# Attention and FFN block on one core: the first batch's projections on full rows, weights split in pieces, and a skewed tail

**Profiler page.** The page is one execution under the profiler, slowest core; times in us unless marked ns, Lnnn a source line. Parts: engine busy times, 40 slices in busy tenths (PEclk is TensorE's granted clock), DMA queues, the critical chain, the costliest instruction groups (busy, mean ns, idle before and its releaser), DMA issues.

```text
span 2896.7 us, 57544 instructions
## 1 busy us (share of the span) xinstructions
PE 2715.2 (94%) x18176; PEld 1703.9 (59%) x18176; DVE 2133.4 (74%) x3452; ACT 1724.2 (60%) x3022; POOL 925.9 (32%) x1470
## 2 busy tenths in 40 slices
PE   5888888999999999999999999999999999999965
PEld 4444445666666666666656666666666666555464
DVE  3554545788888878887788888888887887777766
ACT  2555555666666666666566666666666666666511
POOL 1222222333333333333333333333333333333222
PEclk8888889999999999999999999999999999999976
DMA  8334345545554555456545554555456544443231
GB/s 206 105 88 119 95 105 149 149 131 158 160 149 133 155 163 151 133 150 166 143 123 162 159 148 133 155 162 147 134 156 162 156 128 134 137 125 109 81 122 45
DMA packets 410877, 397.20 MB, mean 137 GB/s; under 512 B 38880, under 2 KB 366688, under 8 KB 410464
## 3 DMA queue, kind: packets, MB, share of 16 engines
q1 hardware_dynamic: 334816, 351.76, 44.7%
q10 hardware_dynamic: 75776, 41.95, 4.8%
HBM read 141.97 MB, written 109.05 MB: 87 GB/s over the span
## 4 chain that ended last, share of the span: by engine, by line
PE 85%; DVE 5%; issue 4%; DMA 3%; POOL 1%; ACT 1%; SPq 1%; DVEq 0%; POOLq 0%; ACTq 0%
PE context L1134 32%; PE score L1124 25%; PE side L1101 16%; PE side L1070 6%; PE context L1070 4%; DVE neg_max L829 2%; DMA v_pair<-v_scr 1%; DMA v_scr<-v_out 1%; DVE c_out L788 1%; PE side L1076 1%; DVE stats L794 0%; PE context L1150 0%; DVE mix L873 0%; DVE att L800 0%; DMA xt<-xt 0%
## 5 line engine op out<-in xcount | busy, mean ns | idle before, releaser
L645 ACT ACTIVATE e_ring<-score,neg_max 128x1024 f32<-128x1024 f32 x1024 | 1137.0, 1112 | 814.8 <-DVE neg_max L829 813.8
L829 DVE TENSOR_REDUCE neg_max<-score 128x1 f32<-128x1024 f32 x1024 | 1219.7, 1213 | 406.8 <-PE score L1124 406.1
L1134 PE MATMUL context<-e_ring,v_scaled 128*64 128x512 f32 x4096 | 955.6, 609 | 34.9 <-POOL v_scaled L516 34.8
L1124 PE MATMUL score<-q,k_own 64*128 64x512 f32 x3072 | 841.8, 406 | 37.4 <-ACT e_ring L645 32.4
L1124 PE MATMUL score<-q,k_moved 64*128 64x512 f32 x3072 | 840.8, 406 | 2.1 <-ACT e_ring L645 0.5
L1124 PEld LDWEIGHTS score<-q,k_own 64*128 64x128 f32 x3072 | 544.3, 186 | 298.6 <-ACT e_ring L645 205.7
L1134 PEld LDWEIGHTS context<-e_ring,v_scaled 128*64 128x64 f32 x4096 | 276.0, 138 | 583.0 <-issue 524.0
L1124 PEld LDWEIGHTS score<-q,k_moved 64*128 64x128 f32 x3072 | 544.2, 186 | 71.4 <-ACT e_ring L645 12.9
L1101 PE MATMUL side<-xt,w 64*128 64x512 f32 x3072 | 536.4, 389 | 8.6 <-issue 6.1
L516 POOL TENSOR_TENSOR v_scaled<-v_pair,e_inv 128x128 f32<-128x128 f32 x512 | 201.7, 400 | 1008.0 <-DVE e_inv L833 943.5
L1101 PEld LDWEIGHTS side<-xt,w 64*128 64x128 f32 x3072 | 416.8, 185 | 66.3 <-issue 6.5
(11 more groups left out here) (131 smaller groups left out, 3088.8 us busy)
## 6 DMA issues: line engine op xcount, KB each, us to landing
k_moved<-k_own SPq DMA_DIRECT2D x256, 256.0 KB, 3.7
w<-w SPq DMA_DIRECT2D x128, 320.0 KB, 5.9
v_pair<-v_scr SPq DMA_DIRECT2D x64, 512.0 KB, 5.1
c_scr<-c_out ACTq DMA_DIRECT2D x64, 512.0 KB, 5.8
c_low_scr<-c_out SPq DMA_DIRECT2D x64, 512.0 KB, 5.3
c_in<-c_scr SPq DMA_DIRECT2D x60, 512.0 KB, 3.9
c_in<-c_low_scr SPq DMA_DIRECT2D x60, 512.0 KB, 4.8
v_scr<-v_out SPq DMA_DIRECT2D x112, 256.0 KB, 2.3
```

The source lines that it names most:

```text
L645: act.activation(e_ring[:, (2 * kt + h) % (2 * E_KEYS), :], score[h][:, :], ACT.Exp, bias=neg_max[:, kt % 2, h:h + 1], accum_out=e_sum[:, ...
L829: dve.reduce_max(neg_max[:, kt % 2, h:h + 1], score[h][:, :], AX.X, negate=True).then_inc(max_done, 1)
L1124: mm = pe.matmul(score[h][:, halves(c)], k[rows, kp, keys], q_tile(qp, par, c)[rows, :], start=term == 0, stop=term == 2)
L1134: mm = pe.matmul(context[head_rows(h), halves(c)], v_scaled[:, kt % E_KEYS, head_rows(h)], e_ring[:, (2 * kt + h) % (2 * E_KEYS), halves(c ...
```

**Starting point.**

| What | Value |
|---|---|
| Median of three runs | 2898.65 us |
| Profiled execution | 2898.91 us, span 2896.7 us |
| Granted clock of the tensor engine, mean | 0.964 |
| PE, DVE, ACT, POOL busy in the span | 2715.2, 2133.4, 1724.2, 925.9 us |
| PE busy in 20 to 40, 40 to 60, 60 to 80 us | 12.98, 15.14, 12.09 us, clock 0.79, 0.83, 0.74 |
| PE busy in 220 to 400 us (batch 0) | 152.17 of 180 us, clock 0.89 |
| PE busy in 800 to 2600 us | 1787.31 of 1800 us, clock 1.00 |
| PE, DVE, ACT, POOL busy in 2820 to 2840 us (the end rounds) | 14.28, 14.51, 3.51, 5.93 us, clock 0.60 |

**Reference program.**

```python
def attn(x):                       # per head h: q, k, v = x @ w.T + b
    scores = einsum('bhqp,bhkp->bhqk', q, k) / sqrt(64)
    attn = softmax(scores, axis=2)             # over the queries
    ctx = einsum('bhqk,bhkp->bqhp', attn, v)   # heads concatenated: 1024 wide
    return concat @ l_w.T + l_b                # 256 wide
def ffn(x):
    x_prev = x shifted by one token (zeros first)
    xr, xk = mu * x + (1 - mu) * x_prev        # one mu each
    return sigmoid(xr @ W_r) * (relu(xk @ W_k) ** 2 @ W_v)
x = x + layernorm(attn(layernorm(x)))
x = x + layernorm(ffn(layernorm(x)))
```

**Modification.** It touches three stretches.

- Head: x is split into `xt[:, 1]` with all 128 rows, and v, q and k of the first slot are projected with 128-row matmuls from it and from v weights held in `c_out` and `c_in`; a v tile is 12 matmuls of 128 rows in place of 24 of 64 rows, which ran two at a time. The first v pair is also written straight into `v_pair`. The exchanged copies of the v weights and of x are still made, by DMA during and after the head. The first q, k weights are loaded from the scalar queue at the start. The output and FFN weights are loaded and split in eight pieces, one in each slot of batch 0.
- Batch 0: q's last half runs beside k's last half, and v beside v in the third and fourth side stretches. Both `in_v` copies now come after the slot's last maximum, and both go through `v_out`. ScalarE's copy of the fourth q, k half moves ahead.
- Tail: `last_slot` is replaced by a loop over single steps of four tiles in a skewed order. Contexts and residuals are loaded ahead into idle buffers, the tile buffers lie in an eight-deep ring, two layernorm applications, the high splits and the last sum move from DVE to ACT and POOL, and the last pair's context is read from `c_out` directly.

The diff, cut:

```diff
 
-            return (context, score[1])[t % 2][:, halves(c)]
+            bank = (score[1], score[0], context, score[1], context, None, context, None)[t]
+            return side[c][:, :] if bank is None else bank[:, halves(c)]
 
         def first_v_out(t):
 
-            return e_ring[:, (4, 5, 0, 1)[t % 4], :]
...
+            return (n - first) * steps + step
+
+        def t_ring(n, part):
+            return e_ring[:, n % 8, bass.ts(part, D)]
+
+        def t_att_tile(n):
+            return t_ring(n, 0)
+
+        def t_x1_tile(n):
+            return x1[:, n % 2, :] if n < T_ATT else t_ring(n, 1)
...
                 load_x(0)
-                load_w(0, 0)
-                sp.dma_start(raw_wl, wl).then_inc(wl_dma, 16)
-                sp.dma_start(raw_ffn, ffn).then_inc(ffn_dma, 16)
-                for g in range(2):
+
+                def move_first(g):
                     sp.wait_ge(first_low, 4 * g + 4)
-                    split = first_split(4 * g)
-                    swap_rows(split[:, :, :, 1, :], split[:, :, :, 0, :], first_other_dma[g])
                     for other in range(2):
                         sp.dma_start(xt[head_rows(g), 0, :, :, other, :].bitcast(F32),
-                                     split[head_rows(g ^ other), :, :, 0, :].bitcast(F32)).then_inc(first_xt_dma, 16)
-                    if g == 0:
-                        move_w(0)
-                load_w(1, 1)
-                for t in range(KT):
+                                     first_split(4 * g)[head_rows(g ^ other)].bitcast(F32)
+                                     ).then_inc(first_xt_dma, 16)
+
+                def store_first_v(t):
                     sp.wait_ge(first_out, 2 * t + 2)
                     sp.dma_start(v_scr[0, :, :, t, :].rearrange("g p c -> p g c"),
                                  first_v_out(t).rearrange("p (g c) -> p g c", c=P)
                                  ).then_inc(first_v_dma[t % 4], 16)
-                    if t == 4:
-                        move_k(0, 0, 0)
-                    if t == 5:
-                        move_k(0, 0, 1)
-                for d in first_v_dma:
-                    sp.wait_ge(d, 16 * KT // 4)
-                load_v(0, 0)
+
+                def move_wv(dst, part):
+                    for r in range(2):
+                        for other in range(2):
+                            sp.dma_start(dst[head_rows(r), :, other, :].bitcast(F32),
+                                         first_wv[part][head_rows(r ^ other), :, halves(r)].bitcast(F32)
+                                         ).then_inc(wv_rows_dma, 16)
+
+                move_first(0)
+                move_k(0, 0, 0)
+                move_first(1)
+                load_w(1, 1)
+                for p in range(2):
+                    load_weights(p)
+                sp.dma_start(l_bias[:, :], lb.partition_broadcast(P)).then_inc(bias_dma, 16)
+                sp.dma_start(mu_sb[:, :, :], mu).then_inc(bias_dma, 16)
+                for t in range(2):
+                    store_first_v(t)
+                move_wv(wv_hi, HI)
+                store_first_v(2)
+                move_k(0, 0, 1)
+                store_first_v(3)
+                move_wv(wv_lo, LO)
+                store_first_v(4)
                 move_w(1)
+                for t in range(5, KT):
+                    store_first_v(t)
                 move_xn(0, 0, 1, 0)
...
+                else:
+                    load_tail()
                 if s.w:
                     move_w(s.i + 2)
                 if s.xt:
...
+            def tail():
+                sp.wait_ge(att_done, T_OUT + 1)
+                load_tail_context(T_OUT + 6)
+                sp.wait_ge(att_done, T_OUT + 2)
+                load_tail_context(T_OUT + 7)
+                for n in range(T_FF, SLOTS):
+                    sp.wait_ge(t_out, n - T_FF + 1)
+                    reused = T_MIX <= n < T_MIX + 2
+                    sp.dma_start(out_tiles[n], t_ff_tile(n)
+                                 ).then_inc(reused_out_dma[n - T_MIX] if reused else out_dma, 16)
...
                 exps_ahead(s, 6)
+                if s.thin:
+                    full_qk(s.i + 1, (s.p + 1) % PAIRS, 3)
                 exps_ahead(s, 7)
-                if not s.thin:
+                if s.thin:
+                    high_qk(s.i + 1, 1 - s.par, 3)
+                else:
                     split_next(s, 3)
                 exps_ahead(s, 8)
+                if s.first:
+                    act.wait_ge(wv_rows_dma, 128)
                 keep_context(s.i)
-                store_context(s.i, s.b, s.p)
-                if s.thin:
-                    split_next(s, 3)
+                if s.more:
+                    store_context(s.i, s.b, s.p)
...
+            def tail():
+                for k in range(T_ATT, SLOTS + 3):
+                    if T_MIX <= k - 2 < SLOTS:
+                        tail_relu(k - 2)
+                        tail_exp(k - 2)
+                        tail_ka_high(k - 2)
+                    if k < SLOTS:
+                        tail_att_norm(k)
+                    if k - 1 < SLOTS:
+                        tail_mix_high(k - 1)
+                    if k < SLOTS:
+                        tail_keep_y(k)
+                    if T_FF <= k - 3 < SLOTS:
+                        tail_ff_norm(k - 3)
+
...
                 in_moments(0)
-                dve.wait_ge(bias_dma, 96)
-                for t in range(KT):
+                dve.wait_ge(v_bias_dma, 16)
+
+                def first_v_tile(t):
                     if t >= 4:
                         dve.wait_ge(first_v_dma[t % 4], 16 * (t // 4))
                     for c in range(2):
                         dve.wait_ge(first_v, 2 * t + c + 1)
                         dve.tensor_tensor(first_v_out(t)[:, halves(c)], first_bank(t, c),
                                           v_bias[:, halves(c)], ALU.add).then_inc(first_out, 1)
-                    if t == 4:
-                        dve.wait_ge(weights_high, 1)
-                        low(wl_lo[:, :, :], raw_wl, wl_hi[:, :, :])
-                    if t == 5:
-                        dve.wait_ge(weights_high, 2)
-                        low(ffn_lo[:, :, :, :].rearrange("p w c d -> p w (c d)"), raw_ffn,
-                            ffn_hi[:, :, :, :].rearrange("p w c d -> p w (c d)")).then_inc(weights_split, 1)
+                        if c == 0:
+                            dve.tensor_tensor(v_pair[:, 0, t, :], first_bank(t, 0)[:, 0:P],
+                                              v_bias[:, 0:P], ALU.add).then_inc(first_pair, 1)
+
+                first_v_tile(0)
+                first_v_tile(1)
                 in_norm(0)
-                in_split(0)
-                for kt in range(2):
-                    for h in range(2):
-                        maximum(0, kt, h)
-                    inverse(0, kt)
+                first_v_tile(2)
+                in_split(0, FIRST_AT_XN)
+                for t in range(3, 6):
...
                 max_ahead(s, 9, 0)
+                if s.first:
+                    dve.wait_ge(wv_rows_dma, 128)
                 keep_low_context(s.i)
                 max_ahead(s, 9, 1)
                 if s.thin:
+                    dve.wait_ge(v_done, v_at(s.i, V_ORDER[1]))
+                    in_v(s.i, V_ORDER[0])
                     in_v(s.i, V_ORDER[1])
                 if s.xt:
                     in_split(s.i + 1)
                 if s.ffn:
                     tail_square(o)
                 inverse_ahead(s, 9)
+                if s.thin:
+                    low_weights(s.p)
                 if s.ffn:
                     tail_gate(o)
...
+            def tail():
+                for k in range(T_ATT, SLOTS + 3):
+                    if T_MIX <= k - 2 < SLOTS:
+                        tail_squared(k - 2)
+                    if k < SLOTS:
+                        tail_attention(k)
+                    if k - 1 < SLOTS:
+                        tail_mix(k - 1)
+                    if k < SLOTS:
+                        tail_residual(k)
+                    if T_FF <= k - 3 < SLOTS:
+                        tail_gated(k - 3)
+                    if k < SLOTS:
+                        tail_y(k)
+                    if T_MIX <= k - 2 < SLOTS:
+                        tail_divisor(k - 2)
+
...
-                    if t % 4 == 0:
-                        pe.wait_ge(first_other_dma[t // 4], 32)
-                    if t == 4:
-                        pe.wait_ge(first_xt_dma, 64)
-                        ready_qk(0)
-                        project_pair(unit_qk(0, 0), unit_qk(1, 0))
-                    if t == 5:
-                        pe.wait_ge(f_done, f_at(0, 1))
-                        project_pair(unit_qk(2, 0), unit_qk(3, 0))
-                    if t >= 2:
-                        pe.wait_ge(first_out, 2 * t - 2)
-                    tile = first_split(t)[:, :, :, :, bass.ts(t % 4, P)]
```

(166 more changed lines are left out.)

421 lines of the change are left out of this document (312 added, 109 removed).

**Effect.** The kernel now needs 0.72% less time.

The changed kernel takes 2877.52 us (four runs, 2875.65 to 2878.88), the kernel before 2898.22 us in its four runs: ratio 0.9928, 95% interval 0.9911 to 0.9945. That is 20.7 us less, where 47 us less had been forecast; the range began at 2833 and ended at 2873 us.

What follows compares the result with a forecast made beforehand. The prediction took the tensor engine as full through the 64 slots, so the change acts in the head, batch 0's turns and the tail: -36 + 24 - 35 = -47 us, giving 2852 us, range 2833 to 2873 us.

Steps and rivals of the forecast that it cites:

- the step that failed: Head: with v tiles 6 and 7 filling the turn after the first scores, the first weighted sum comes some 36 us earlier.
- full rows save the engine nothing: Head: twelve full-row matmuls cost PE the same as 24 half-row ones; only waits for exchanged copies and weight splits go.
- the chain of copy, store, copy, store and load: Batch 0, end of slot: the second v copy waits for the first store, 3.0 us more per slot, 24 us over eight.
- the longer gap costs clock: Batch 0, counter-case: longer gaps keep the clock low, a slot loses 6 us; with no tail gain, 2911 us; slower: 0.04.
- the rounds: Tail: contexts loaded ahead and skewed steps give 9.5 to 10 us a round, 3.3 us less, 27 us over eight.
- the opening: Tail, its start: about 8 us less from the loads, beside the 27 us of the rounds, 35 us in all.
- The reason given for the round: Tail: PE has about 9.4 us of work a round, 5.27 of them the projection; rounds expected at 9.5 to 10 us.
- All three terms: Whole kernel: head -36 us, batch 0 +24 us, tail -35 us, together -47 us.

**Why the prediction was wrong.**

**The main cause.** The kernel gained only 20.7 us because the eight slots of batch 0 gave back 30 of the 53 us that the head and the tail saved. A slot works on one pair of heads, and the turn between two slots is the stretch from a v copy to the first weighted sum of the next slot, in which the tensor engine waits. Both v copies of a slot now go, one after the other, through one buffer, and the next v pair is loaded only when both stores have landed: a turn took 12.9 in place of 8.9 us, and 12.6 against 8.9 in the mean of the eight. With the old order of batch 0 put back alone the kernel took 2847.0 us, 30.5 us less than the changed one; with the new order put alone into the kernel before, that kernel took 2923.2 us, 25.2 us more. With a buffer of its own for the second copy the changed kernel took 2854.1 us, so about 23 of the 30 us are the second copy's wait for the first store.

Of this loss the prediction had named 24 us. That 47 us had been forecast and 20.7 came has no one cause: 10 us are lacking in the head, 8 in the tail, 6 in batch 0, and 3 are spread.

**Head: the step that failed.** The first scores were forecast near 42 us and came at 40.95 us (72.75 before). What failed is the next step, that with v tiles 6 and 7 filling the wait behind them the first weighted sum would come some 36 us earlier. It came at 51.53 in place of 83.21 us, 31.7 us earlier, no more than the scores did: from the first scores to it were 10.6 us, as 10.5 before, since the two v tiles put 2.94 us of matmuls each into that stretch. Behind it another 5.6 us were lost, so that the gain at slot 0's v copy was 26.1 us. The exponentials of the third key tile waited until 58.49 us for the store of v tile 5, which stood in the sync queue behind the moves of the low v weights. With those moves put behind the stores, the way from the first scores to slot 0's v copy took 46.6 in place of 53.6 us, and the kernel 2871.4 us; 26.1 and 7.0 would make 33 us, an estimate, still not 36. The step read the tensor engine's work and not the queue that empties the buffer. That full rows save the engine nothing was right: twelve full-row matmuls take 2.72 us, and 24 half-row ones in twelve steps took 2.72 us at full clock. The Trainium skill, TensorEngine Tiling (Array Packing), section Theoretical Speedup, has up to twofold for a dimension of 64; this trace agrees, with two half-row matmuls in the time of one full one.

**Batch 0: mechanism right, size too small.** The prediction had the chain of copy, store, copy, store and load, and gave it 3.0 us a slot, 24 us in all. Measured are 3.9 us a slot and 29.5 us from slot 0 to slot 8. The sum of the rows was short by little things: the second copy began 3.2 us behind the first in seven turns and 4.6 us in one, where the store took 3.75 us; it took 0.70 in place of 0.61 us; and the load took 5.46 us in one turn against 5.00. That the longer gap costs clock had been named as a risk, and little of it is seen: the first weighted sum after the gap took 6.00 us against 5.94 us before, and over seven slots the tensor engine was busy 276.3 us at a clock of 0.86 against 273.6 us at 0.89, 0.4 us a slot.

**Tail: the rounds right, the opening wrong.** Forecast were 9.5 to 10 us a round, 27 us over eight rounds; measured are 9.96 us against 13.2 and 26.0 us. The further 8 us forecast from loading contexts ahead at the opening are not there: from the last context copy to the first output bias both kernels take 8.1 us, since VectorE first does the reciprocal of the slot's own FFN step in both, which ends just ahead of the bias. The context load of 4.6 us that the loads ahead removed lay inside the first round (13.9 us before, 10.4 now), and was so counted twice. The reason given for the round, the tensor engine's own 9.4 us of work, does not hold: PE was busy 53.15 of 70 us, 7.6 us a round, and waited in each round for y, the tile after its second layernorm. What the round follows in the changed kernel is a loop over four engines: y, its transpose, the k projection, relu, square and the next bias, 9.55 us, and 10.95 us where the matmuls in it ran at a granted clock of 0.50, not 1.00. With the square moved out of the way a round still took 9.97 us, now over GpSimd's low splits and VectorE's reciprocal: two loops of nearly one length stand beside each other.

**The sum.** Head -36 forecast and -26 measured, batch 0 +24 and +30, tail -35 and -27, and 3 us of spread in slots 8 to 63: -47 against -20. All three terms erred to the same side, and the range was drawn as though they would not.

**A cause of the turn's length that was there before.** The load of the next v pair waits for stores that it doesn't need in the first seven slots, in the kernel before too. Without that wait the changed kernel took 2839.3 us, 38.2 us less and less than with the old order and the wait (2847.0 us). What the old order would take without the wait no run shows; the first store of 2.3 us still lay in the turn of the changed order. The Trainium skill, DMA: Bandwidth & Descriptors, section Anatomy of one DMA, says of DMAs issued by GpSimd that a fixed cost of about 2 us is mostly the wait until the write is confirmed. Here a 256 KB store, issued from the sync queue, takes 2.31 us until the next engine is released, its movement included; which part of it is confirmation no run here splits.

**What to carry to other kernels.**

When two results are made to come out together, look at the buffer behind them: if they leave through one buffer, the second copy waits for the first one's store, and a gap that repeats in every slot gets a store and a copy longer. In a head that has been made dense, read the queue that drains the buffers in its program order, since a store that frees a buffer can be worth more than a move whose data is needed only later (7.0 us here). When a loop of waits between engines is opened, measure the next one first: here it was as long. When several terms of a sum each lean on "nothing else binds next", give the range room for all of them to fall short together.

**What the runs showed that had not been expected.**

- The profiled executions of two kernels that are the same up to the tail stood 6.3 us apart at its start (2753.31 and 2759.57 us), and 2.6 us apart at the first scores already. A difference of a few us between medians has to be placed by landmarks in the trace before it is given to an edit.
- Taking the wait of the v loads for the stores out gave more (38.2 us) than putting the order back (30.5 us), though it left the copies in line: the load of 5 us weighed more than the second store.
- In the tail the granted clock rose only from 0.71 (2775 to 2845 us before) to 0.85 (2778 to 2848 us after), and rounds with the k projection at 2.47 us stand beside rounds with 1.30 us for the same twelve matmuls; such a round takes 10.95 in place of 9.55 us.
